# Two matmul operand tiles merged into one, with their elements alternating

## The chip, the cores and the metric

The kernel runs on one core of a Trainium2 chip. The metric is the device time in microseconds of that core from start to end. Some words that are used below: TensorE (PE in the profile) multiplies a stationary operand, which a separate weight load (PEld) brings into its array, with a moving operand that streams through it column by column; VectorE (DVE), ScalarE (ACT) and GpSimd (POOL) are the elementwise engines; SyncE (SP) issues the DMAs. SBUF is the on-chip memory, 128 partitions of some hundred kilobytes; PSUM holds what TensorE writes.

## The reference

Two layers, each a cross attention and a feed-forward part, over 8 batches of 128 rows of 512 features. Before each of the four parts the rows are normalised, and its result is added to them:

```python
x = x + _L0_xattn_ref(_layernorm(x, axis=-1), ctx_4096, ctx_4096, Wq, Wk, Wv, Wo)    # 32 heads of 16, 8 key heads
x = x + _L0_ffn_ref(_layernorm(x, axis=-1), weight, bias, lora_A, lora_B, starts)     # 512 -> 512 and LoRA
x = x + _L1_xattn_ref(_layernorm(x, axis=-1), ctx_4096, ctx_4096, Wq, bq, Wk, bk, Wv, bv, 16)   # softmax over batch and head
x = x + _L1_ffn_ref(_layernorm(x, axis=-1), W_base, b_base, enc0, enc1, coefs0, coefs1, mask0, mask1)
```

The change touches the operand of three products of the normalised rows with a 512 x 512 matrix: the query projection of layer 0 (`query @ Wq`), the query projection of layer 1 (`x @ W.T + bias`), and the last feed-forward part (`einsum('bsd,od->bso', x, W_base)` with the folded update).

## The kernel before

Every product of these projections is made in float32r, the form of float32 that TensorE takes in one pass, from a high part (the value rounded to float32r) and a low part (what is left). Three passes make one product: high with high, high with low, low with high. In `passes` they stand at lines 494, 495 and 496, and `project` runs them over the C = 4 chunks of 128 features.

The normalised rows of batch b of layer part `layer` go through the step `XT layer b` on three engines. TensorE transposes `xn` into a PSUM bank in four 128 x 128 pieces (L693). ScalarE copies the bank to `xT_h`, which rounds it to float32r (L992). VectorE subtracts `xT_h` from the bank and writes `xT_l` (L1242). Both tiles have the shape chunk x (batch parity) x token, `[C, 2, P]` per partition; two batches are held at a time, and the tokens of a batch are 128 elements in a row, 4 bytes apart. The steps of layer part 1 write other tiles, `fT_h` and `fT_l`; the 24 steps of the parts 0, 2 and 3 write `xT_h` and `xT_l`.

Who reads them:

- `Q0 p half` (query projection of layer 0): a pair p of batches is the moving operand, 256 columns (both batches of the pair, which follow each other in the tile), and a 128 x 128 piece of the weights is stationary. 4 pairs x 4 column blocks x 4 chunks x 3 passes are 192 passes.
- `Q1 g` (query projection of layer 1): the same over 16 groups, 16 x 4 x 3 = 192 passes.
- `F1 b` and `FH 1 half` (last part): here one batch's 128 tokens are the stationary operand, and the weights are the moving one, 512 columns in the seven `F1` steps (84 passes) and 256 columns in the two `FH` steps of the last batch (24 passes).

The key and value projections have the same build over the tiles `ctxT_h` and `ctxT_l` of the context, and `F0` over `fT_h` and `fT_l`; these tiles are not touched.

The order of the work is written out by hand: one list of steps for each engine, and semaphores with constant counts between them. No scheduler or pool decides anything. ScalarE's and VectorE's parts of a step free the PSUM bank of its transposes, and VectorE's part is what `Q0`, `Q1`, `F1` and `FH` wait for. In the profile's names of matmuls, the moving operand stands first and the stationary one second: `ps<-xT_h,slot_h` streams `xT_h`, `ps<-slot_h,xT_h` holds `xT_h` in the array.

Of the kernel before, what the change touches and what calls it, by code (L numbers as in the profile page):

```python
# [6 lines left out]
F32R = mybir.dt.float32r  # L7
# [7 lines left out]
P = 128  # L15
C = D // P
# [185 lines left out]
def build(nc, x, ctx, wkv, wq0, wo, la, lb, w0, starts, wk1, wq1, wv1, biases, bv1, wbase, bbase, enc,  # L202
          coefs, masks, dft, eye, table, out):
    with ExitStack() as always:
        def sb(name, shape, dt=F32, where=always):
            return where.enter_context(nc.sbuf_tensor(name, [P] + list(shape), dt))
# [10 lines left out]
        ident_r = sb("ident_r", [P], F32R)  # L217
        ctx_in = sb("ctx_in", [2, D])
        ctxT_h, ctxT_l = sb("ctxT_h", [C, 2, P], F32R), sb("ctxT_l", [C, 2, P], F32R)
        xT_h, xT_l = sb("xT_h", [C, 2, P], F32R), sb("xT_l", [C, 2, P], F32R)  # L220
        xn = sb("xn", [NXN, D])
        stats = sb("stats", [4, 6])
        moments = sb("moments", [2, B, 2])
# [1375 lines left out]
```

## Time and profile before

| | us |
|---|---|
| device time, median of 3 runs | 294.10 (293.99 to 294.46) |
| span of the profiled execution, first to last instruction | 292.5 |
| the median less the span | 1.6 |
| TensorE busy | 284.9 (97% of the span) |
| VectorE busy | 234.3 (80%) |
| ScalarE busy | 167.4 (57%) |
| GpSimd busy | 146.6 (50%) |

The profiled execution has no total of its own on record beside its span, so what lies around the span is taken as the 1.6 us by which the median of the runs is longer. Busy time counts instructions; matmuls are pipelined, so the duration of one is longer than the distance between the starts of two, and it is the distance that adds up to time. TensorE's granted clock is 1.00 of full speed, 2.4 GHz, throughout.

### The profile page before, as it was taken

What the parts mean: (1) busy time and instruction counts of PE and PEld (TensorE: products, weight loads), DVE (VectorE), ACT (ScalarE), POOL (GpSimd) and SP (SyncE); (2) the same over time, 40 slices, a digit from 0 to 9 for tenths busy, and PEclk for the clock granted to TensorE, in tenths of its full rate; (3) what the DMA queues carried; (4) which work ended last, traced back from release to release, by engine and by line L of the source; (5) the groups of instructions that cost most, each with busy time, mean ns of one, the idle gap of its engine ahead of it and who ended that gap; (6) DMA issues with size and microseconds to landing.
All of it is one profiled execution on the core that took longest, in us unless ns stands there. A gap on an engine that the chain in (4) does not pass through costs nothing.

```text
span 292.5 us, 6282 instructions
## 1 busy us (share of the span) xinstructions
PE 284.9 (97%) x2136; PEld 224.2 (77%) x2136; DVE 234.3 (80%) x358; ACT 167.4 (57%) x284; POOL 146.6 (50%) x194
## 2 busy tenths in 40 slices
PE   7999999999999999999999999999999998999996
PEld 2689676856784675788988998989977687888875
DVE  5589987779978966665778868899977999998752
ACT  5965868876488398834445454466444475343310
POOL 6594332061414048504304661696097879875742
PEclk9999999999999999999999999999999999999999
DMA  7987454757377542490332515225635321000222
GB/s 224 348 224 277 147 210 146 242 182 256 90 252 233 170 128 94 148 255 20 103 100 51 135 26 131 57 60 145 172 107 156 109 72 38 2 0 3 108 89 92
DMA packets 35784, 39.52 MB, mean 135 GB/s; under 512 B 3928, under 2 KB 21848, under 8 KB 35754
## 3 DMA queue, kind: packets, MB, share of 16 engines
q1 hardware_dynamic: 35754, 39.13, 43.9%
q8 instruction: 18, 0.29, 0.4%
q14 instruction: 12, 0.10, 0.1%
HBM read 20.48 MB, written 6.29 MB: 92 GB/s over the span
## 4 chain that ended last, share of the span: by engine, by line
PE 81%; DVE 7%; POOL 4%; issue 3%; ACT 2%; DMA 1%; POOLq 0%; DVEq 0%; ACTq 0%
PE ps L494 16%; PE ps L496 15%; PE ps L495 15%; PE ps L783 5%; PE ps L693 5%; PE ps L859 4%; PE ps L750 3%; PE ps L772 3%; PE ps L898 3%; PE ps L871 2%; PE ps L796 1%; PE ps L909 1%; DMA out<-XB 1%; PE ps L706 1%; DVE xn L1225 1%
## 5 line engine op out<-in xcount | busy, mean ns | idle before, releaser
L1464 POOL TENSOR_TENSOR slot_l<-stg,slot_h 128x512 fp32r<-128x512 f32 x19 | 25.3, 1343 | 41.9 <-ACT slot_h L967 41.9
L1260 DVE TENSOR_REDUCE mx<-ps 128x8 f32<-128x1024 f32 x32 | 38.1, 1214 | 2.5 <-PE ps L750 2.2
L494 PE MATMUL ps<-xT_h,slot_h 128*128 128x256 f32 x128 | 36.9, 288 | 0.0
L496 PE MATMUL ps<-xT_h,slot_l 128*128 128x256 f32 x128 | 36.0, 281 | 0.0
L495 PE MATMUL ps<-xT_l,slot_h 128*128 128x256 f32 x128 | 35.9, 281 | 0.0
L1046 ACT ACTIVATE PT<-ps 128x1024 f32<-128x1024 f32 x32 | 31.2, 1026 | 4.2 <-PE ps L772 4.1
L1476 POOL TENSOR_SCALAR var_eps<-moments 128x1 f32<-128x1 f32 x32 | 7.5, 235 | 41.8 <-DVE moments L1221 40.9
L1506 POOL TENSOR_TENSOR zpart<-P 128x512 f32<-128x512 f32 x16 | 21.2, 1323 | 10.8 <-ACT P L1123 9.8
L1123 ACT ACTIVATE P<-ps 128x1024 f32<-128x1024 f32 x16 | 16.4, 1025 | 17.0 <-PE ps L871 17.0
L494 PEld LDWEIGHTS ps<-xT_h,slot_h 128*128 128x128 f32 x128 | 24.2, 189 | 1.7 <-issue 0.4
L992 ACT ACTIVATE xT_h<-ps 128x512 fp32r<-128x512 f32 x24 | 14.1, 600 | 18.3 <-PE ps L693 15.4
L495 PEld LDWEIGHTS ps<-xT_l,slot_h 128*128 128x128 f32 x128 | 24.2, 189 | 0.2
L496 PEld LDWEIGHTS ps<-xT_h,slot_l 128*128 128x128 f32 x128 | 24.2, 189 | 0.0
L1279 DVE TENSOR_TENSOR X<-ps,X 128x512 f32<-128x512 f32 x24 | 16.3, 683 | 9.3 <-PE ps L496 5.3
L1219 DVE BATCH_NORM_STATS2 stats<-X 128x6 f32<-128x512 f32 x32 | 21.8, 682 | 0.7 <-DMA X<-in_x 0.5
L1315 DVE TENSOR_REDUCE M<-ps 128x128 fp32r<-128x1024 f32 x16 | 19.2, 1217 | 3.0 <-PE ps L859 3.0
L967 ACT ACTIVATE slot_h<-stg 128x512 fp32r<-128x512 f32 x28 | 19.0, 700 | 3.2 <-PE ps L831 1.8
L693 PE MATMUL ps<-ident,xn 128*128 128x128 f32 x128 | 19.1, 276 | 1.1 <-DVE xn L1225 0.7
L1480 POOL TENSOR_TENSOR rstd<-var_eps,minus_half 128x1 f32<-128x1 f32 x32 | 18.6, 583 | 2.7
L693 PEld LDWEIGHTS ps<-ident,xn 128*128 128x128 f32 x128 | 14.5, 140 | 6.6 <-DMA ident<-in_eye 1.6
L1469 POOL TENSOR_TENSOR ctxT_l<-ctx_in,ctxT_h 128x512 fp32r<-128x512 f32 x10 | 12.9, 1292 | 12.1 <-ACT ctxT_h L976 12.1
L1242 DVE TENSOR_TENSOR xT_l<-ps,xT_h 128x512 fp32r<-128x512 f32 x24 | 16.2, 682 | 3.4 <-ACT xT_h L992 3.2
(175 smaller groups left out, 853.4 us busy)
## 6 DMA issues: line engine op xcount, KB each, us to landing
ctx_in<-in_ctx SPq DMA_DIRECT2D x20, 256.0 KB, 3.0
QS<-Q_h SPq DMA_DIRECT2D x16, 256.0 KB, 3.3
o_dram<-OTs SPq DMA_DIRECT2D x16, 256.0 KB, 2.2
Q<-Q1d SPq DMA_DIRECT2D x64, 64.0 KB, 2.1
X<-in_x SPq DMA_DIRECT2D x8, 256.0 KB, 5.4
stg<-in_wq SPq DMA_DIRECT2D x8, 256.0 KB, 5.1
QS<-Q_l SPq DMA_DIRECT2D x8, 256.0 KB, 3.2
O<-o_dram SPq DMA_DIRECT2D x8, 256.0 KB
```

The source lines that it names most:

```text
L494: eng.matmul(dst, left[0], right[0], start=start, stop=False)
L495: eng.matmul(dst, left[0], right[1], start=False, stop=False)
L496: return eng.matmul(dst, left[1], right[0], start=False, stop=stop)
L693: last = pe.transpose(dst[:, c * P:(c + 1) * P], xn[:, n % NXN, c * P:(c + 1) * P], ident[:, :])
L967: act.activation(hi, src, ACT.Copy).then_inc(w_hi, 1)
L1046: act.activation(PT[:, g2, :], wide(step).rearrange("p k n -> p (k n)"), ACT.Exp, scale=SCALE0).then_inc(act_freed, 1)
L1219: dve.bn_stats(stats[:, STATS[step] % 4, :], X[:, b, :]).then_inc(stat_done, 1)
L1260: dve.tensor_reduce(mx[:, b % 2, :].rearrange("p (x r) -> p r x", r=REP)[:, r, :], wide(step).rearrange("p k (g t) -> p (k g) t", g=4), AX ...
L1315: dve.tensor_reduce(M[:, g // C, 1 + g % C, :], wide(step).rearrange("p k (j q) -> p q (k j)", j=JH), AX_X, ALU.max, negate=True).then_inc ...
L1464: pool.tensor_tensor(lo, src, hi.bitcast(F32), ALU.subtract).then_inc(w_lo_pool, 1)
L1480: root = pool.tensor_tensor(rstd[:, layer % 2, b:b + 1], var_eps[:, n % 4:n % 4 + 1], minus_half[:, :], ALU.pow)
L1506: pool.tensor_tensor(zpart[:, :, :], P1[:, g, 0:JH, :], P1[:, g, JH:T, :], ALU.add).then_inc(z_step, 1)
```

## The change

One tile `xT` takes the place of `xT_h` and `xT_l`. It has a last dimension of two, and the old names become views of it: index 0 of that dimension is the high part of an element, index 1 the low part. So the high and low parts of a token lie side by side, and the tokens of each part are 8 bytes apart where they were 4. The bytes taken in SBUF are the same, and everything allocated after it stays where it was.

```diff
-        xT_h, xT_l = sb("xT_h", [C, 2, P], F32R), sb("xT_l", [C, 2, P], F32R)
+        xT = sb("xT", [C, 2, P, 2], F32R)
+        xT_h, xT_l = xT[:, :, :, :, 0], xT[:, :, :, :, 1]
```

No instruction is added, removed or moved on any engine, and no semaphore wait changes. What changes is the step of the access patterns of 24 copies of ScalarE (output), 24 subtractions of VectorE (second input and output), 384 moving operands and 108 stationary operands of TensorE.

## Rows read from the trace of the kernel before

**Rows 1.** The page: busy time, and the chain that ended last by engine and line

```profile
span 292.5 us, 6282 instructions
PE 284.9 (97%) x2136; PEld 224.2 (77%) x2136; DVE 234.3 (80%) x358; ACT 167.4 (57%) x284; POOL 146.6 (50%) x194
...
PE 81%; DVE 7%; POOL 4%; issue 3%; ACT 2%; DMA 1%; POOLq 0%; DVEq 0%; ACTq 0%
PE ps L494 16%; PE ps L496 15%; PE ps L495 15%; PE ps L783 5%; PE ps L693 5%; PE ps L859 4%; PE ps L750 3%; PE ps L772 3%; PE ps L898 3%; PE ps L871 2%; PE ps L796 1%; PE ps L909 1%; DMA out<-XB 1%; PE ps L706 1%; DVE xn L1225 1%
```

**Rows 2.** Instructions that touch the tile xT_h: count, ns min/median/max, first and last start

```profile
L494 PE MATMUL ps<-xT_h,slot_h x128: 276/280/387, 12.9 to 213.1; 128*128 128x256 f32 x128
...
L494 PEld LDWEIGHTS ps<-slot_h,xT_h x36: 187/188/192, 260.5 to 289.1; 128*128 128x128 f32 x36
L494 PE MATMUL ps<-slot_h,xT_h x36: 278/389/481, 260.5 to 289.3; 128*128 128x512 f32 x28, 128*128 128x256 f32 x8
...
L992 ACT ACTIVATE xT_h<-ps x24: 579/598/645, 8.4 to 284.2; 128x512 fp32r<-128x512 f32 x24
L1242 DVE TENSOR_TENSOR xT_l<-ps,xT_h x24: 657/682/692, 9.0 to 284.8; 128x512 fp32r<-128x512 f32 x24
```

**Rows 3.** Timeline of TensorE in a Q1 step (start us, us): 256-column passes

```profile
143.16 0.28 PE L494 MATMUL ps<-xT_h,slot_h 128*128 128x256 f32 x1
143.27 0.28 PE L495 MATMUL ps<-xT_l,slot_h 128*128 128x256 f32 x1
...
144.46 0.28 PE L496 MATMUL ps<-xT_h,slot_l 128*128 128x256 f32 x1
```

**Rows 4.** Timeline of TensorE at the end: F1 passes, then FH passes

```profile
271.42 0.40 PE L495 MATMUL ps<-slot_l,xT_h 128*128 128x512 f32 x1
...
276.41 0.40 PE L496 MATMUL ps<-slot_h,xT_l 128*128 128x512 f32 x1
...
286.74 0.28 PE L494 MATMUL ps<-slot_h,xT_h 128*128 128x256 f32 x1
...
289.49 0.28 PE L496 MATMUL ps<-slot_h,xT_l 128*128 128x256 f32 x1
```

**Rows 5.** Groups by form (mean ns behind the busy us): weight loads of 32 columns

```profile
L783 PEld LDWEIGHTS ps<-PT,V 128*32 128x32 f32 x128 | 3.0, 108 | 6.0 <-issue 3.9 <-DVE rec L1269 0.8 <-ACT PT L1046 0.7
```

**Rows 6.** Timeline of ScalarE: L967 reading 64 bytes apart, then in a row

```profile
12.50 1.18 ACT L967 ACTIVATE slot_h<-stg 128x512 fp32r<-128x512 f32 x1
...
20.64 0.63 ACT L967 ACTIVATE slot_h<-stg 128x512 fp32r<-128x512 f32 x1
```

**Rows 7.** Groups by form: reductions of VectorE, and copies of ScalarE of two sizes

```profile
L1260 DVE TENSOR_REDUCE mx<-ps 128x8 f32<-128x1024 f32 x32 | 38.1, 1214 | 2.5 <-PE ps L750 2.2
...
L1353 DVE TENSOR_REDUCE R<-ZA 128x128 f32<-128x640 f32 x3 | 4.0, 1330 | 0.1
...
L1001 ACT ACTIVATE K_h<-ps 128x256 fp32r<-128x256 f32 x4 | 1.5, 380 | 0.8 <-PE ps L725 0.8
...
L1184 DVE TENSOR_REDUCE own<-ident 128x4 f32<-128x128 f32 x1 | 0.4, 377 | 0.0
...
L1194 DVE TENSOR_REDUCE n_started<-started 128x8 f32<-128x32 f32 x1 | 0.2, 186 | 0.0
```

**Rows 8.** Engines by stretch: us, busy PE, PEld, DVE, ACT, POOL, clock, DMA

```profile
20.00:60.00 40.00, 39.68 (x295) 28.84 (x293) 35.60 (x49) 30.83 (x56) 13.31 (x19) 1.00 0.60 200
...
258.00:292.50 34.50, 31.46 (x283) 26.52 (x281) 22.76 (x41) 9.09 (x16) 19.47 (x25) 1.00 0.17 62
```

**Rows 9.** Timeline of the first XT steps and of the last two

```profile
8.40 1.07 ACT L992 ACTIVATE xT_h<-ps 128x512 fp32r<-128x512 f32 x2
...
282.24 0.68 DVE L1242 TENSOR_TENSOR xT_l<-ps,xT_h 128x512 fp32r<-128x512 f32 x1
282.84 0.54 DVE L1225 TENSOR_SCALAR xn<-X,moments,rstd 128x512 f32<-128x512 f32 x1
```

## The prediction

> **What bounds the kernel now.** I read the page's busy times and chain first. TensorE is busy 97% of the span, and the chain of work that ended last lies on it for 81%, nearly half of the span on the three passes of `passes` alone [rows 1]. The stretches say the same more closely: TensorE has no room between 20 and 60 us (39.7 of 40), while in the last 34.5 us it has 3 us of gaps [rows 8]. So whatever one pass becomes longer is paid nearly in full, and what VectorE and ScalarE become longer is paid only where TensorE waits for them. Then I read the instructions that touch the tile, for their counts [rows 2], and timelines for the distance between starts, which is what counts on TensorE.
>
> In a Q1 step eleven distances take 144.46 - 143.16 = 1.30 us, 118 ns for a pass of 256 columns [rows 3]. Between 271.42 and 276.41 there are 22 distances of 512-column passes, 4.99 us, 227 ns each [rows 4]. The 256 further columns cost 109 ns, 0.425 ns a column, one column in each cycle of 2.4 GHz (0.417) within the rounding. So TensorE takes a contiguous float32r element from SBUF in every cycle, and the read of the moving operand is not what holds it up today.
>
> **What one operand with a step of 8 bytes costs.** No row has such an operand; that is the unknown of this change. The rows on either side are contiguous operands (4 bytes) and operands 16, 64 and 512 bytes apart, all on the elementwise engines.
>
> - ScalarE, L967: 0.63 us for 512 elements in a row, 1.18 us where they are 64 bytes apart [rows 6]. Its time for an element is (598 - 380) / 256 = 0.85 ns [rows 2, 7], so the wide step costs another 0.55 / 512 = 1.07 ns: about two element times in place of one (2.3).
> - VectorE, 512 bytes apart in SBUF (L1353): 1330 / 640 = 2.1 ns an element, against 1214 / 1024 = 1.2 ns for a reduction whose elements lie in a row in PSUM [rows 7]. That is two element times in place of one.
> - VectorE, 16 bytes apart (L1184 against the small contiguous L1194): (377 - 186) / (128 - 32) = 2.0 ns an element [rows 7]. So 16 bytes already cost the whole price, and 512 bytes cost no more.
>
> These three fit one picture: SBUF is fetched in words, a fetch takes two element times, and elements in a row are free because at least two of them share a word. The word is then at least 8 bytes (two elements) and at most 16 (beyond that 16-byte steps would still share). With a word of 16 bytes two elements of a step of 8 still share one, one fetch in two element times, and the change costs nothing. With a word of 8 each element needs its own, and everything that touches `xT` doubles. The rows do not decide between 8 and 16. I take 16 and a price of zero; with a linear reading between 4 bytes (nothing) and 16 (all of it) a third of the price would stand, and I keep the whole price as the other end.
>
> [...]
>
> **The change part by part.**
>
> 1. Moving operands of Q0 and Q1: 384 passes of 256 columns, 128 in each of the three lines, of which the one of L494 stands in [rows 2]. At two elements a word: 384 x 0 = 0. The other end is bounded by the contiguous pace: four elements of a 16-byte word are used in 4 x 0.425 = 1.70 ns, so a fetch takes 1.70 ns at most, and with two elements used of each a column takes 0.85 ns at most; with a word of 8 bytes (fetch within 0.85 ns) the same 0.85 comes out. That is 0.425 x 256 = 109 ns a pass, and 384 x 0.109 = 42 us, nearly all on the path, since TensorE is full where these passes stand. I take 0.
>
> 2. Stationary operands of F1 and FH: 108 weight loads of 128 columns. A load of 128 columns lasts 188 ns, one of 32 columns 108 ns [rows 2, 5], so the load itself runs at 80 / 96 = 0.83 ns a column, 107 ns. Doubled it would be 213 ns. In F1 a load has the 227 ns of the pass before it, and stays hidden. In FH the 24 passes stand 23 distances in 289.49 - 286.74 = 2.75 us, 120 ns apart [rows 4], and each would grow to about 213: 24 x 0.093 = 2.2 us, at the very end, with nothing beside it. I take 0, with 2.2 as the bound. A load runs at half TensorE's column rate, so a fetch slow enough to hurt the moving operand need not hurt it, and I hold this the safer of the two.
>
> 3. ScalarE writes `xT_h` 8 bytes apart, 24 times 598 ns [rows 2]. Bound: the 0.55 us of the wide read for each [rows 6], 13 us of ScalarE's time. ScalarE is busy 57% [rows 1]; in 20 to 60 us it has 9 us left [rows 8].
>
> 4. VectorE writes `xT_l` and reads `xT_h` 8 bytes apart, 24 times 682 ns. Bound: one more element time (1.06 ns, half of 2.1) x 512 = 0.54 us for each, 13 us. VectorE has 4.4 us left of 40 between 20 and 60 us [rows 8], with six of these in it.
>
> What of 3 and 4 would be on the path: at the start both copies of ScalarE (8.40 us) stand ahead of its weight splits, on which Q0 waits [rows 9], 2 x 0.55 = 1.1 us; at the end the subtraction at 282.24, whose end VectorE's `xn` and then the transposes wait for [rows 9], with its copy before it, about 1 us; between 20 and 60 us VectorE would be at 35.6 + 6 x 0.54 = 38.8 of 40 us, and I put 1 us there. Together about 3 us of 26. I take 0, as no row shows that a write differs from a read and the word argument serves both; 3 is kept as the size of this case.
>
> 5. Nothing else moves: the instructions, their order, the waits, the DMAs and the addresses behind the tile are the same. Two batches of a pair still follow each other at one step of 8 bytes, so a pass is still one instruction with 256 columns.
>
> The sum: 292.5 (span) + 1.6 (around it) + 0 + 0 + 0 + 0 = 294.1 us, the median of the runs.
>
> **The rivals.**
>
> - *TensorE can't stream it at full rate: about 336 us, slower.* One mechanism in one place, the 384 moving operands: either the word is 8 bytes, or a fetch on TensorE takes longer than two of its element times, 0.85 ns. It decides there: up to 0.85 ns the change is free, at 1.70 ns it costs the whole 42 us, and in between in proportion (a fetch of 1.2 ns would cost 0.18 x 256 x 384 = 17 us). Against it: two other engines fetch in two element times of their own. For it: those are fetches of about 2 ns, TensorE has to be more than twice as quick, and all the trace proves is 1.70. With a word of 8 bytes the 3 and 2 us below come on top, 341 us.
> - *Only the small users pay: about 297 us, slower.* Writes that fill half of a word at a time (3 us, parts 3 and 4), or the weight loads of FH (2.2 us, part 2). For it: no row has a scattered write. Against it: they need a slower rate than the reads that would share the rule, and both elementwise engines have idle time beside 22 of the 24 steps. Both together would give 299.
> - *Faster: about 293 us.* The high and low part of one token come from the same word, and two different passes use them at different times, so nothing is fetched less often. The passes already take a column in each cycle. I know of no way in which this gains, beyond a shift in how engines meet at their waits.
>
> **How the numbers follow.** No change, 294.1 us: 0.66. TensorE slower, anywhere from 300 to 341 us: 0.17. Small users, 296 to 300 us: 0.14. Faster by over 0.2%: 0.03. What differs by less than 0.2%, 0.6 us, a measurement of this kernel can't tell from no change. Slower is then 0.17 + 0.14 = 0.31, faster 0.03, within 0.2% 0.66. The range from 293.5 to 300 holds the first and the third case, 0.80, and leaves TensorE's case and the gain outside. The likeliest case alone would be 293.5 to 294.7.
>
> **What would show each step.** In the profile of the changed kernel the eleven distances of a Q1 step should again take 1.30 us, and the granted clock 1.00. Part 2 is right if the FH passes stay 120 ns apart and the loads at 188 ns; a load of about 290 ns with FH passes over 200 ns apart would show the weight side alone. Parts 3 and 4 are right if L992 keeps its 598 ns and L1242 its 682 ns (each stands one line lower in the changed kernel); 1.1 to 1.2 us would mean that a word is 8 bytes or that a scattered write pays. The prediction fails as a whole if the distances in Q0 and Q1 grow: at 227 ns the price is the full 42 us, and what lies between gives the fetch time of TensorE directly.

## The result, and the profile after

The changed kernel takes 335.75 us (median of 4 runs, 335.53 to 336.68) against 294.05 us (293.21 to 294.46): a ratio of 1.143, with a 95% interval from 1.140 to 1.146. It is slower by 41.7 us, at the same granted clock of 1.00. No change had been forecast, with a range up to 300; the time lies on the first rival, which was put at about 336 us, with a chance of 0.17 for anything from 300 to 341.

The page of the changed kernel (busy time, as [rows 1]):

```profile
span 334.9 us, 6282 instructions
PE 326.6 (98%) x2136; PEld 257.2 (77%) x2136; DVE 232.9 (70%) x358; ACT 167.8 (50%) x284; POOL 146.8 (44%) x194
```

The span is 42.4 us longer and TensorE is busy 41.7 us more, while the elementwise engines do the same work in the same time (within 1.4 us each). The instructions on the tile (count, ns min/median/max, first and last start, as [rows 2]) say which ones on TensorE:

```profile
L495 PEld LDWEIGHTS ps<-xT,slot_h x128: 186/207/210, 12.8 to 254.2; 128*128 128x128 f32 x128
L495 PE MATMUL ps<-xT,slot_h x128: 387/409/483, 12.9 to 254.4; 128*128 128x256 f32 x128
...
L495 PEld LDWEIGHTS ps<-slot_h,xT x36: 193/195/198, 302.2 to 331.6; 128*128 128x128 f32 x36
L495 PE MATMUL ps<-slot_h,xT x36: 278/394/488, 302.2 to 331.7; 128*128 128x512 f32 x28, 128*128 128x256 f32 x8
...
L993 ACT ACTIVATE xT<-ps x24: 614/640/715, 8.1 to 326.6; 128x512 fp32r<-128x512 f32 x24
L1243 DVE TENSOR_TENSOR xT<-ps,xT x24: 658/686/705, 8.8 to 327.2; 128x512 fp32r<-128x512 f32 x24
```

A pass with the tile as the moving operand lasts 409 ns at the median where it lasted 280. A pass with the tile as the stationary operand is as it was (394 against 389), and so are its loads (195 against 188). ScalarE's copy has 640 ns for 598, VectorE's subtraction 686 for 682. What counts on TensorE is the distance between starts. The timeline of a Q1 step, and then of the FH passes (start us, us; as [rows 3, 4]):

```profile
166.87 0.40 PE L495 MATMUL ps<-xT,slot_h 128*128 128x256 f32 x1
...
169.39 0.41 PE L497 MATMUL ps<-xT,slot_l 128*128 128x256 f32 x1
...
329.18 0.28 PE L495 MATMUL ps<-slot_h,xT 128*128 128x256 f32 x1
...
331.93 0.28 PE L497 MATMUL ps<-slot_h,xT 128*128 128x256 f32 x1
```

Eleven distances take 169.39 - 166.87 = 2.52 us, 229 ns each, where they took 1.30 us, 118 ns. The distances in Q0 are the same (21 of them from 13.14 to 17.91 us, 227 ns each). The 384 passes of Q0 and Q1 make (229 - 118) x 384 = 42.6 us of it, which is the 42.4 us of the span. The 23 distances of the FH passes take 2.75 us (from 329.18 to 331.93), to the hundredth what they took before.

So the place of the loss was plain from the two profiles. Its law was not: why a float32r pass with elements 8 bytes apart takes twice as long, and a weight load hardly longer.

### The profile page after: what moved, and what is told of

Same layout as the page of the kernel before. It is cut to its first block, busy times and chain, and to the rows that moved or that the text cites. A ratio compares the mean times of both kernels' runs of the same rounds, so it can differ in the third digit from the quotient of the medians.

```text
span 334.9 us, 6282 instructions
## 1 busy us (share of the span) xinstructions
PE 326.6 (98%) x2136; PEld 257.2 (77%) x2136; DVE 232.9 (70%) x358; ACT 167.8 (50%) x284; POOL 146.8 (44%) x194
## 4 chain that ended last, share of the span: by engine, by line
PE 85%; DVE 4%; POOL 4%; issue 2%; ACT 2%; DMA 1%; POOLq 0%; DVEq 0%; ACTq 0%
PE ps L495 19%; PE ps L497 18%; PE ps L496 18%; PE ps L784 5%; PE ps L694 4%; PE ps L860 4%; PE ps L751 3%; PE ps L773 3%; PE ps L899 2%; PE ps L872 2%; DMA out<-XB 1%; PE ps L797 1%; PE ps L910 1%; PE ps L707 1%; POOL zpart L1507 1%
## 5 line engine op out<-in xcount | busy, mean ns | idle before, releaser
L495 PE MATMUL ps<-xT,slot_h 128*128 128x256 f32 x128 | 52.9, 413 | 0.0
L496 PE MATMUL ps<-xT,slot_h 128*128 128x256 f32 x128 | 52.5, 410 | 0.0
L497 PE MATMUL ps<-xT,slot_l 128*128 128x256 f32 x128 | 52.5, 410 | 0.0
L495 PEld LDWEIGHTS ps<-xT,slot_h 128*128 128x128 f32 x128 | 26.2, 204 | 4.0 <-issue 0.4
L497 PEld LDWEIGHTS ps<-xT,slot_l 128*128 128x128 f32 x128 | 26.6, 208 | 2.6
L496 PEld LDWEIGHTS ps<-xT,slot_h 128*128 128x128 f32 x128 | 26.2, 205 | 2.4
L993 ACT ACTIVATE xT<-ps 128x512 fp32r<-128x512 f32 x24 | 15.2, 646 | 19.2 <-PE ps L694 16.4
L1109 ACT ACTIVATE Q1d<-ps,bias_qk 128x256 fp32r<-128x256 f32 x16 | 7.6, 476 | 31.3 <-PE ps L497 31.3
L1305 DVE SCALAR_TENSOR_TENSOR Q1d<-ps,bias_qk,Q1d 128x256 fp32r<-128x256 f32 x16 | 7.7, 483 | 18.5 <-ACT Q1d L1109 18.5
L968 ACT ACTIVATE slot_h<-stg 128x512 fp32r<-128x512 f32 x28 | 18.9, 698 | 2.7 <-PE ps L832 1.8
```

The costliest lines, as they stand in the source:

```text
L495: eng.matmul(dst, left[0], right[0], start=start, stop=False)
L496: eng.matmul(dst, left[0], right[1], start=False, stop=False)
L497: return eng.matmul(dst, left[1], right[0], start=False, stop=stop)
L968: act.activation(hi, src, ACT.Copy).then_inc(w_hi, 1)
```

## Experiments

Three theories stood at the start. A: the moving operand is fetched in words of 8 bytes. B: in lines of 16 bytes, one in about 1.7 ns (an estimate, four contiguous columns of 0.425 ns), so that two elements used of a line are not enough for a column in 0.42 ns. C: any pattern with a gap is slow. D and E came after the first four runs, F and G after the next three, and each is told where it comes up. Each run is compared with the kernel before as measured beside it on the same chip.

### Operand patterns by themselves

Behind the last matmul of the kernel before, TensorE waits for the other engines and then runs 20 groups of six matmuls into a free bank, one pattern for each group. `mov` is a float32r tile of 2048 elements per partition, `w` 128 columns of another.

```diff
+            pe.wait_ge(dve_freed, len(DVE_FREES))
+            for _ in range(6):
+                pe.matmul(d, w, mov[:, 0:256:1], **go)
+            for _ in range(6):
+                pe.matmul(d, w, mov[:, 0:512:2], **go)
...
+            for _ in range(6):
+                pe.matmul(d, sta[:, 0:256:2], mov[:, 0:256], **go)
```

> The kernel before, with 20 groups of six matmuls put behind its last one on TensorE, one operand pattern for each group; what is read is the distance between the starts within a group. For float32r moving operands of 256 columns that lie 4, 8, 12, 16 and 32 bytes apart. Theory A (the moving operand is fetched in words of 8 bytes, one word in at most 0.85 ns): 0.12, 0.23, 0.23, 0.23, 0.23 us; pairs of neighbours with a gap of two between pairs 0.12, the same pairs begun 4 bytes later, so that each straddles two words, 0.23. Theory B (lines of 16 bytes, a line in up to 1.7 ns, two hits not enough): 0.12, 0.23, 0.34, 0.45, 0.45; pairs with a gap 0.23 wherever they begin in a line. Theory C (any step but one halves the rate, whatever the word): 0.12, 0.23 and 0.23 from there on, pairs 0.12 or 0.23 but the same at both starts. Weight loads 8, 16 and 32 bytes apart, with contiguous moving operands: if the load has the same word as the moving side but half its rate, 0.12 for all; if it has lines, the wide ones above 0.20. [...] bfloat16, 512 columns 2, 4, 8 and 16 bytes apart: A 0.22, 0.22, 0.22, 0.44 at the latest where a pair no longer shares a word, so 0.22, 0.22, 0.44, 0.44; B 0.22, 0.22, 0.44, 0.87. The reference's part keeps its 292.5 us of span, and some 25 to 35 us come behind it.

One timeline row holds a group (start us, us from its first start to its last end, x6); the distance is the start of the next group less its own start, divided by six (the group behind L980 starts at 305.60, in the next rows). The first distance of a group often differs from the other five, so these means are good to a few ns. The groups are, in order: 8 bytes apart (L958), 12 (L960), 16 (L962), 32 (L964); in a row from an odd element on (L966); 8 bytes apart from an odd element on (L968); pairs with a gap from an even (L970) and from an odd element on (L972); runs of four with a gap (L974); weights 8, 16 and 32 bytes apart (L976, L978, L980).

```profile
290.98 1.55 PE L958 MATMUL ps<-slot_h 128*128 128x256 f32 x6
292.35 1.54 PE L960 MATMUL ps<-slot_h 128*128 128x256 f32 x6
293.71 1.58 PE L962 MATMUL ps<-slot_h 128*128 128x256 f32 x6
295.11 1.49 PE L964 MATMUL ps<-slot_h 128*128 128x256 f32 x6
296.42 0.92 PE L966 MATMUL ps<-slot_h 128*128 128x256 f32 x6
297.18 1.55 PE L968 MATMUL ps<-slot_h 128*128 128x256 f32 x6
298.54 1.55 PE L970 MATMUL ps<-slot_h 128*128 128x256 f32 x6
299.92 1.56 PE L972 MATMUL ps<-slot_h 128*128 128x256 f32 x6
301.30 0.89 PE L974 MATMUL ps<-slot_h 128*128 128x256 f32 x6
302.03 0.89 PE L976 MATMUL ps<-slot_h 128*128 128x256 f32 x6
302.75 1.57 PE L978 MATMUL ps<-slot_h 128*128 128x256 f32 x6
304.16 1.61 PE L980 MATMUL ps<-slot_h 128*128 128x256 f32 x6
```

| float32r, 256 moving columns | ns between starts |
|---|---|
| in a row, odd start | 127 |
| 8, 12, 16, 32 bytes apart | 228, 227, 233, 218 |
| 8 bytes apart, odd start | 227 |
| pairs with a gap, even and odd start | 230, 230 |
| runs of four with a gap | 122 |
| weights 8, 16, 32 bytes apart, moving in a row | 120, 235, 240 |

About twice at each of the four steps, 218 to 233 ns where the contiguous passes of [rows 3] stand 118 apart: B had 0.45 us for 16 bytes, and is wrong there. Pairs cost in full from an even start too (230 ns), and A is wrong. The plain float32 and the bfloat16 groups of the same run looked quite different (plain float32, 256 columns and two instructions for a matmul: 4, 8 and 16 bytes apart in L982, L984 and L986; bfloat16, 512 columns: in a row in L988, where one record is missing, then 4, 8 and 16 bytes apart in L990, L992 and L994). A row that repeats a line number begins at a later matmul of that group:

```profile
305.60 2.75 PE L982 MATMUL ps<-X,V 128*128 128x256 f32 x12
308.19 2.88 PE L984 MATMUL ps<-X,V 128*128 128x256 f32 x12
310.91 5.60 PE L986 MATMUL ps<-X,V 128*128 128x256 f32 x12
...
315.42 1.08 PE L986 MATMUL ps<-X,V 128*128 128x256 f32 x2
316.57 1.24 PE L988 MATMUL ps<-slot_h 128*128 128x512 bf16 x5
317.64 1.52 PE L990 MATMUL ps<-slot_h 128*128 128x512 bf16 x6
319.00 2.87 PE L992 MATMUL ps<-slot_h 128*128 128x512 bf16 x6
321.69 5.58 PE L994 MATMUL ps<-slot_h 128*128 128x512 bf16 x6
...
325.29 1.98 PE L994 MATMUL ps<-slot_h 128*128 128x512 bf16 x2
```

bfloat16 takes 214 ns for 512 columns in a row, 0.418 ns a column at the granted clock of 1.00 (2.39 columns in a ns; the records give no clock in GHz, and this pace is what the runs show of the 2.4), 227 at 4 bytes, 448 at 8 bytes, and 0.90 us at 16 bytes (four distances from 321.69 to 325.29). Each instruction of plain float32 has 216 ns for its 256 columns at 4 bytes, 227 at 8 and 451 at 16 (ten distances from 310.91 to 315.42). Both follow B: 512 bfloat16 columns 8 bytes apart lie in 256 lines of 16 bytes, and a line comes in 448 / 256 = 1.75 ns with two elements of it used. With one used, at 16 bytes, it is 0.90 us / 512 = 1.76 ns, and for plain float32 451 / 256 = 1.76 ns. With four used, at 4 bytes, 128 lines at that pace would take 224 ns, and 227 were measured; 64 lines in a row would take 112, and the pass has the 214 of its columns.

The last group shows one thing more. From 290.2 to 323.7 us TensorE had run with hardly a gap at a granted clock of 1.00; from there on the profile shows 0.50. All five distances of the group are 0.90 us, before the fall and behind it. So the 1.76 ns of a line stayed the same at half the granted clock.

### The stationary side alone

The tile lies side by side only for the last layer part (`yT`, in memory that is free by then); Q0 and Q1 read contiguous tiles.

```diff
+            yT = sb("yT", [C, 2, P, 2], F32R, third)
+            yT_h, yT_l = yT[:, :, :, :, 0], yT[:, :, :, :, 1]
...
-                    last = project(pe, dst, lambda c: (xT_h[:, c, b % 2, :], xT_l[:, c, b % 2, :]),
+                    last = project(pe, dst, lambda c: (yT_h[:, c, b % 2, :], yT_l[:, c, b % 2, :]),
```

> The side-by-side layout only for the last layer part, where the tile is the stationary operand (8 of the 24 XT steps, 108 weight loads); Q0 and Q1 read contiguous tiles again. All theories that put the price on the moving operand: 294.1 to 294.6 us, FH passes 120 ns apart, loads at 194 ns, the 8 ScalarE copies 0.64 us instead of 0.60. If the stationary side or the writes carried a part of the 42 us: above 296.

Measured: 294.09 us (10 runs) against 293.73, ratio 1.001, interval 0.999 to 1.003. The instructions on the tile:

```profile
L496 PEld LDWEIGHTS ps<-slot_h,yT x36: 194/194/198, 260.3 to 288.9; 128*128 128x128 f32 x36
```

The loads have their 194 ns and the eight copies 635 ns at the median, as in the changed kernel, and the time is that of before. The loss is not in the stationary side. Of the writes this run has only a third in the new layout; the alternating kernel below has them all.

### Pairs, and runs of four

The tile of Q0 and Q1 holds k tokens of the high part, then the same k of the low part; the last layer part reads contiguous tiles.

```diff
-        xT_h, xT_l = sb("xT_h", [C, 2, P], F32R), sb("xT_l", [C, 2, P], F32R)
+        xT = sb("xT", [C, 2, P // RUN, 2, RUN], F32R)
+        xT_h, xT_l = xT[:, :, :, :, 0, :], xT[:, :, :, :, 1, :]
```

With RUN = 2:

> Two tokens of the high part, then the same two of the low part, for Q0 and Q1 (the last part has contiguous tiles): runs of 8 bytes, 16 bytes from run to run, two of the four elements of every 16 bytes used as in the changed kernel. Theory A (words of 8 bytes): each fetch is used in full, 294 to 295 us, eleven distances of a Q1 step 1.30 us. Theory B (lines of 16 bytes and 1.7 ns): no better than the changed kernel, 335 us, 2.50 us. Theory C (any pattern with a step or a second dimension is slow): 335 us.

Measured: 335.67 us, ratio 1.142 (1.139 to 1.146). The timeline has the passes 0.23 us apart:

```profile
159.91 0.41 PE L497 MATMUL ps<-xT,slot_h 128*128 128x256 f32 x1
160.14 0.41 PE L498 MATMUL ps<-xT,slot_h 128*128 128x256 f32 x1
```

With RUN = 4:

> Four tokens of the high part, then four of the low: runs of 16 bytes. Theories A and B both: 294 to 295 us, since a word or a line is used in full. Theory C: 335 us, as the pattern still has two dimensions. If pairs cost and quads don't, the unit is 16 bytes.

Measured: 293.48 us (10 runs) against 293.73, ratio 0.999 (0.997 to 1.000). Pairs cost as much as single elements and fours cost nothing, which speaks for a unit of 16 bytes; an access pattern of two dimensions is not slow in itself, so C in its plain form is out. Four float32r elements fill the 16 bytes. But why then no more than twice at 16 and 32 bytes, where each column needs a line of its own?

### Two streams, or a fast way for runs of four

Theory D answers that with two streams: a float32r pass fetches its even and its odd columns apart, and each stream takes a line of 16 bytes in about 1.75 ns, the pace of the bfloat16 groups (448 ns for 256 lines). In a row each stream finds two of its elements in a line: two streams x 2 elements / 1.75 ns is a column in 0.44 ns. With 8, 16 or 32 bytes, or with pairs, each stream finds one: a column in 0.87 ns, 224 ns for 256. Theory E is the rest of C: a fast way that wants four neighbours in a row, wherever they begin, and one slow way for all else. They part where the columns come in turn from two places.

```diff
+            for _ in range(6):
+                pe.matmul(d.rearrange("p (t k) -> p t k", k=2), w, mov.rearrange("p (b t) -> p t b", b=2)[:, 0:128, :], **go)
+            for _ in range(6):
+                pe.matmul(d.rearrange("p (t k) -> p t k", k=2), w, mov.rearrange("p (b t) -> p t b", b=2)[:, 0:256:2, :], **go)
```

> Twelve groups of six matmuls behind the kernel before, read as the distance between starts. Theory D (two streams: in a float32r pass the even and the odd columns are fetched apart, and each stream takes a line of 16 bytes in about 1.7 ns; plain float32 and bfloat16 have one stream): 256 columns that alternate between two far places, each place read in a row (float32r): 0.12 us, though every column changes the line; alternating with 8 bytes from one column to the next of its place 0.12; with 16 bytes 0.23; going round four places 0.23; runs of four that begin 4 bytes into a line 0.23; bfloat16 256 columns in a row 0.11, 16 bytes apart 0.45, 32 bytes apart 0.45, alternating between two places 0.45; plain float32 alternating 0.45 for each of its two instructions. Theory E (a fast way that wants runs of four neighbours, and one column in 0.87 ns for all else): alternating 0.23 in every form, round four places 0.23, runs of four from any start 0.12.

```profile
290.41 0.83 PE L958 MATMUL ps<-slot_h 128*128 128x256 f32 x6
291.08 0.89 PE L960 MATMUL ps<-slot_h 128*128 128x256 f32 x6
291.80 1.52 PE L962 MATMUL ps<-slot_h 128*128 128x256 f32 x6
293.14 1.04 PE L964 MATMUL ps<-slot_h 128*128 128x256 f32 x6
294.02 1.55 PE L966 MATMUL ps<-slot_h 128*128 128x256 f32 x6
295.38 0.85 PE L968 MATMUL ps<-slot_h 128*128 128x256 bf16 x6
296.07 2.87 PE L970 MATMUL ps<-slot_h 128*128 128x256 bf16 x6
298.76 2.94 PE L972 MATMUL ps<-slot_h 128*128 128x256 bf16 x6
301.52 1.64 PE L974 MATMUL ps<-slot_h 128*128 128x256 bf16 x6
303.00 4.34 PE L976 MATMUL ps<-X,V 128*128 128x256 f32 x12
...
305.82 0.98 PE L976 MATMUL ps<-X,V 128*128 128x256 f32 x3
...
306.64 0.71 PE L976 MATMUL ps<-X,V 128*128 128x256 f32 x2
```

| pattern, 256 columns | D | E | measured, ns |
|---|---|---|---|
| float32r, two places in turn, each in a row (L958) | 120 | 230 | 112 |
| float32r, two places, 8 bytes apart in each (L960) | 120 | 230 | 120 |
| float32r, two places, 16 bytes apart in each (L962) | 230 | 230 | 223 |
| float32r, four places in turn (L964) | 230 | 230 | 147 |
| float32r, runs of four from an odd start (L966) | 230 | 120 | 227 |
| bfloat16 in a row, 16 and 32 bytes apart (L968 to L972) | 110, 450, 450 | | 115, 448, 460 |
| bfloat16, two places in turn (L974) | 450 | | 247 |
| plain float32, two places in turn (L976), each instruction | 450 | | 272 |

In this run TensorE ran without a gap from 289.6 us on; its granted clock was 1.00 up to 302.2 us, 0.50 for the next 3.4 us, and 1.00 again. The first part of L976 fell into that: its instructions stand 0.40 us apart on average up to 305.82, and 272 ns from there (three distances to 306.64), which is the number at the full clock. L974 has the same 243 ns between later starts at either level.

E is wrong in the first, the second, the fourth and the fifth row; D is right in the first, second, third and fifth. With E gone, the runs of four settle the unit at 16 bytes: 122 ns where they begin on a line, 227 off it. D is wrong where one stream goes back and forth between two places (L964, L974, L976): 147, 247 and 272 ns, less than its 230, 450 and 450 for a new line at every column.

### The changed kernel with another order of columns

Two places in turn are just what a pair of batches is. The tile stays side by side, as in the changed kernel; a pass of Q0 and Q1 takes its columns token by token, batch 0 and batch 1 in turn, and the two elementwise engines read the bank in that order.

```diff
-                                   lambda c: [t[:, c, :, :].rearrange("p b t -> p (b t)") for t in src])
+                                   lambda c: [t[:, c, :, :].rearrange("p b t -> p (b t)" if kind == "K1" else "p b t -> p t b") for t in src])
...
-                    act.activation(Q1d[:, g % 2, 0, :, :], place(step)[:, 0:2 * P].rearrange("p (b t) -> p b t", b=2),
+                    act.activation(Q1d[:, g % 2, 0, :, :], place(step)[:, 0:2 * P].rearrange("p (t b) -> p b t", b=2),
```

> The changed kernel's tile as it is, high and low parts side by side; only the order of the columns in a pass of Q0 and Q1 is changed: token by token, batch 0 and batch 1 in turn, so that even columns are all of one batch and odd ones of the other. ScalarE and VectorE read the PSUM bank in that order. Theory D: each stream has two elements in a line of 16 bytes, and the whole loss is gone, 294 to 296 us, eleven distances of a Q1 step 1.30 us. Theory E: no run of four anywhere, 335 us as the changed kernel.

Measured: 294.42 us (10 runs) against 293.74, ratio 1.0015 (0.9995 to 1.0035). All of the 41.7 us is gone within that interval, with the tile where the change put it. The passes have their durations of before, while ScalarE's copies keep those of the change (638 ns at the median):

```profile
L495 PE MATMUL ps<-xT,slot_h x128: 276/280/387, 13.1 to 213.1; 128*128 128x256 f32 x128
```

The same for the 192 passes of Q1 alone:

> The same for the 192 passes of Q1 alone; those of Q0 stay with one batch after the other. Theory D: half of the 42 us is gone, 294 + 192 x 0.11 = 315 us. Theory E: 335 us.

Measured: 315.24 us, ratio 1.075 (1.072 to 1.078), 21.5 us over the kernel before: 192 passes x 0.111 us are 21.3. The price is that of a pass times their number, with nothing hidden.

### What one stream does between several places

Ten more groups of six stand behind the kernel before. Four are bfloat16, with 256 columns taken in turn from two places that lie 256 bytes, 1 KB, 2 KB and 4080 bytes apart (L956 to L962). The others are float32r: pairs in turn from two places 4 KB apart (L964), the pattern of the alternating kernel (L966), the columns taken in turn from four, eight and sixteen places (L968, L970, L972), and columns in a row (L974).

```diff
+            for _ in range(6):
+                pe.matmul(d.rearrange("p (t k) -> p t k", k=2), sta_b[:, 0:P], mov_b[:, 0:128*2].rearrange("p (b t) -> p t b", b=2)[:, 0:128, :], **go)
...
+            for _ in range(6):
+                pe.matmul(d.rearrange("p (t b k) -> p t b k", b=2, k=2), w, mov.rearrange("p (b t k) -> p t b k", b=2, k=2)[:, 0:64, :, :], **go)
```

> Ten groups of six matmuls behind the kernel before, for what theory D left open: columns that alternate between two places cost a single stream 0.25 us for 256 columns (bfloat16) and not the 0.45 of a new line of 16 bytes at each column. Theory F (a line is quicker to reach if the one before it lay far away, by its distance): bfloat16 alternating between places 256 bytes, 1 KB, 2 KB and 4080 bytes apart gives different times, from 0.25 up to 0.45. Theory G (two lines are kept, and the distance does not matter): the same 0.25 for all four. For float32r, pairs taken in turn from two places 4 KB apart: D with one line kept 0.23, with F or G 0.15 as the four places before. Alternating between two places 1 KB apart with 8 bytes between the columns of a place, the pattern of the alternating kernel: 0.12 by all. Going round 4, 8 and 16 places that are 256, 128 and 64 bytes apart: D with one line kept 0.23 for all; F or G between 0.12 and 0.23.

```profile
290.22 1.63 PE L956 MATMUL ps<-slot_h 128*128 128x256 bf16 x6 [0.52 <-DVE XB L1445]
291.69 1.62 PE L958 MATMUL ps<-slot_h 128*128 128x256 bf16 x6
293.15 1.62 PE L960 MATMUL ps<-slot_h 128*128 128x256 bf16 x6
294.61 1.62 PE L962 MATMUL ps<-slot_h 128*128 128x256 bf16 x6
295.86 1.37 PE L964 MATMUL ps<-slot_h 128*128 128x256 f32 x6
...
296.55 0.68 PE L964 MATMUL ps<-slot_h 128*128 128x256 f32 x3
297.05 0.89 PE L966 MATMUL ps<-slot_h 128*128 128x256 f32 x6
297.77 1.02 PE L968 MATMUL ps<-slot_h 128*128 128x256 f32 x6
298.63 1.51 PE L970 MATMUL ps<-slot_h 128*128 128x256 f32 x6
299.94 1.51 PE L972 MATMUL ps<-slot_h 128*128 128x256 f32 x6
301.27 0.91 PE L974 MATMUL ps<-slot_h 128*128 128x256 f32 x6
```

The distance between the two places makes no difference: 244, 243 and 243 ns at 256 bytes, 1 KB and 2 KB. The fourth group, at 4080 bytes, has six matmuls in 1.62 us like the others, so its pace is the same. (The start shown for the first matmul of pairs, 295.86, lies 0.03 us behind the one before it and is out of step, so neither the fourth group nor the pairs are read from it.) F is out.

Pairs in turn from two places take 167 ns (three distances from 296.55 to 297.05), round four places 143, round eight and sixteen 218 and 222. D with one line kept had 230 for all of these, and is wrong for the pairs and the four places. One line kept for a stream does not account for that; what the runs show is a gain at four places that is gone at eight. The numbers that were put down for G came out within 0.02 us, but its mechanism is not shown: two lines kept would, by themselves, have made the alternation of bfloat16 free (115 ns), and it takes 243. What it is stays open. The pattern of the alternating kernel (L966) takes 120 ns, as expected by all.

## Why the prediction was wrong

**What bounds the kernel** was right: TensorE was full where the change lengthened its passes (39.7 of 40 us between 20 and 60 in both kernels), and what a pass became longer was paid in full, 42.6 us by the timeline and 41.7 us by the device time.

**Part 1, the moving operands, is the step that failed.** It took 0 and kept 42 us as the other end; the runs showed the other end. The zero came from taking two elements of a 16-byte word to be enough. That was the author's choice, as no row decided it, and no run shows it for the moving operand: in its place a pass cost 111 ns more. Two things in it were right: the unit is 16 bytes, and the bound by the contiguous pace (a fetch within 1.70 ns, so 0.85 ns a column with two used of each) gave 109 ns a pass, where 111 were measured. What was wrong is the way from ScalarE and VectorE to TensorE: a fetch had cost them two of their element times, and the step took over the ratio. The runs showed the time instead: a line costs one stream of TensorE 1.75 ns, close to the 1.9 ns of ScalarE and the 2.0 to 2.1 ns of VectorE that [rows 6, 7] gave. In TensorE's element times of 0.42 ns that is four, and four elements of a line is what full speed took (122 ns in runs of four, 230 in pairs), where VectorE's subtraction did with two. What would have told was in the prediction, in the rival's own words: all that the trace proved was 1.70 ns. That the contiguous stream uses this up was seen only later, and against the prediction's reading that the read is not what holds it up: 512 float32r columns in a row take 227 ns [rows 4], as 512 bfloat16 columns do that lie in just as many lines (4 bytes apart), while bfloat16 in a row, in half the lines, takes 214. By hindsight the chance of 0.17 was low, as no row put the fetch of TensorE under the 1.70 ns.

Two elements used of a 16-byte line were enough for VectorE's subtraction (686 ns for 682, with an input and the output 8 bytes apart) and for the weight load (195 for 188). No run has ScalarE read SBUF 8 bytes apart. For the moving operand they were not: two give bfloat16 half its speed (448 ns for 512 columns 8 bytes apart), four give nearly all of it (227 ns, against 214 in a row).

**Part 2, the weight loads**, was right: 0, with FH passes 120 ns apart and loads at 195 ns. Its reason agrees with the runs: a load takes a column in 0.83 ns [rows 2, 5], so two elements used of a line give it 1.67 ns for the line, close to the 1.75 of the moving side. At 16 bytes, one element in a line, the load does bind (235 ns between starts with the moving operand in a row, 120 at 8 bytes).

**Parts 3 and 4**, the writes, were right in the sum and nearly so in the rows. ScalarE pays 42 ns for a copy of 512 elements 8 bytes apart, 24 x 42 = 1.0 us of its time, VectorE 4 ns. With the tile as it is and the passes mended, the kernel takes what it took before within the interval, so at most about 1 us of it, the upper end of the interval, is on the path.

**The rivals.** The first came true in its place, its size and its time (335.75 against 336), by its second mechanism: a fetch on TensorE longer than 0.85 ns (1.75), and not a word of 8 bytes. The second (small users, 297 us) is refuted for the weight loads by the run with the stationary side alone (294.09 against 293.73), and for the writes by the alternating kernel, which has all 24 of them and all the loads (294.42 against 293.74). What showed the first in the profile is what the prediction named: distances of 227 ns or more in Q0 and Q1.

**The range** left out the only case that was both costly and bounded by a full resource.

## What to carry to other kernels

Where TensorE bounds a stage, as here, the elements of a moving operand should lie in a row: 256 float32r columns took 122 ns in runs of 16 bytes that begin on 16 and 227 in runs that begin off it, and 112 to 120 ns in an order in which the even and the odd columns are each at most 8 bytes apart, 223 where they are 16; with weights 8 bytes apart the passes stood 120 ns apart, with 16 bytes 235. If a layout must scatter an operand, first look whether another order of its columns brings the elements of a line together again; here that was worth all of the 42 us, at a cost that could not be told from zero (294.42 us against 293.74). To carry a cost from one engine to another, carry the time of the fetch (here 1.75 ns, against 1.9 and 2.0 to 2.1), not its ratio to the element time (four, against two).

## What the hardware showed that was not expected

- A line of 16 bytes cost a moving bfloat16 operand 1.75 ns (448 ns for 256 columns 16 bytes apart, 460 at 32 bytes), and the same at half the granted clock (0.90 us for 512 columns 16 bytes apart at 1.00 and at 0.50).
- float32r cost about twice and no more at 8, 12, 16 and 32 bytes (218 to 233 ns for 256 columns, against 118 in a row). Two streams, even and odd columns, would explain this, the pairs (230 ns), the runs of four (122 ns on a line, 227 ns off it) and the alternating places (112 to 120 ns). It is a model that foretold two kernels' times (294.42 and 315.24 us), and was not seen directly; its first form, with one line kept for a stream, is wrong where a stream goes back and forth between two places (147 ns where it had 230).
- While the moving operand was slow (229 ns between starts), loads of contiguous weights showed 207 ns instead of the 188 of the kernel before.
- Alternating between two places cost a bfloat16 operand less than a line for each column (243 ns for 256 columns, against 448), and the same with 256 bytes to 4080 bytes between the places (1.62 or 1.63 us for six matmuls in each group); the reason is open.
